# Statistics, squares and slot stores moved between engines in a transformer tower kernel

### What is the reference?

```
h = tok(x)                      # sin/cos features (27 steps) times a weight, f32 accuracy
h = concat(cls_tok, h)          # 4 sequences of 1 + 512 tokens, 192 features
h = h + attn(layernorm(h))
h = h + ffn(layernorm(h))

def attn(x):
    w = x @ w_qkv                                # 12 heads of 64
    logits = sum((w / norm(w, axis=tokens))**2, axis=-1) * temp
    Pi = softmax(logits, axis=tokens)
    dots = einsum(Pi_norm, w * w)
    return (-(w * Pi) / (1 + dots)) @ w_out + b_out

def ffn(x):                                      # 2 shared experts, 8 routed, top 2
    return shared(x).sum / 2 + sum over top 2 of weight * expert(x)
```

### Which lines change?

Four things are moved. The stores of routed slot tiles go from ScalarE's queue to SyncE's: ScalarE no longer waits for the evacuated tile. The statistics of sequences 0 and 1 are taken within the last feature round, one before each of its low parts, so both normalisations come before the rows of the second half are added, and the peak of the expert weights (`over_partitions`) after that. The squares of the first sequence's chunks are taken by VectorE from the copied chunk, with the statistics of sequences 2 and 3 between them; ScalarE only copies. The transposes of sequence 1 go ahead of the first projection on TensorE, and their columns ahead of the first copies on ScalarE.

```diff
@@ sync
+            def store(j, n):
+                sp.wait_ge(s_rye, j + 2)
+                sp.dma_start(slots_y[bass.ds(j * P, P), :], sy[:, n]).then_inc(s_rst[n], 16)
+            for i in range(PEEL + 1):
+                for n in range(2):
+                    store(2 * i + n, n)
             sp.wait_ge(s_ya, B + 2)
             sp.wait_ge(s_exlow, 2 * NE)
             load_gate_up(sh_raw[1], 1, s_shw[1])
             sp.dma_start(sh_dn_sb[1][:], sh_dn[1]).then_inc(s_shw[1], 16)
+            with sp.Fori(PEEL + 1, SLOT_TILES // 2) as i:
+                for n in range(2):
+                    store(2 * i + n, n)
@@ scalar, attention_columns
+                    if b == 0:
+                        nc.scalar.activation(w_sb[:, 0, c], head, ACT.Copy, scale=qkv_down[:]).then_inc(s_qe, 1)
+                        continue
                     nc.scalar.activation(w_sb[:, b % 2, c], head, ACT.Copy, scale=qkv_down[:])
                     nc.scalar.activation(w_sq[:, b % 2, c], head, ACT.Square, scale=qkv_down[:],
                                          accum_out=norm_sq[:, c:c + 1]).then_inc(s_qe, 1)
@@ scalar, after the feature rounds
             norm_columns(0, 0)
+            norm_columns(0, 1)
             attention_columns(0, [0, 1])
...
-            norm_columns(0, 1)
@@ scalar, routed tiles
-            def store(j, n):
-                act.wait_ge(s_rye, j + 2)
-                act.dma_start(slots_y[bass.ds(j * P, P), :], sy[:, n]).then_inc(s_rst[n], 16)
...
                     hidden_columns(2 * i + n - 1, 1 - n)
                     silu(2 * i + n, n)
-                    store(2 * i + n - 1, 1 - n)
                     for p in split_beside(2 * i + n):
                         high_part(p)
@@ vector, feature rounds
                     phases(trip + 1, 0)
+                    if trip == 2 * TRIPLES - 1:
+                        dve.wait_ge(s_hrow, HT_)
+                        dve.wait_ge(s_cls, 16)
+                        deviation_inputs(0, 0)
                     low_features(trip, 1)
+                    if trip == 2 * TRIPLES - 1:
+                        deviation_inputs(0, 1)
                 low_features(trip, 2)
@@ vector, after them
-            dve.wait_ge(s_hrow, HT_)
-            dve.wait_ge(s_cls, 16)
-            deviation_inputs(0, 0)
-            deviation_inputs(0, 1)
+            normalise(0, 0)
+            normalise(0, 1)
+            other_half_rows(1)
             dve.wait_ge(s_norm, NORM_PIECES)
             over_partitions(weight_norms, peak_column, peak_row, peak, s_peak)
-            normalise(0, 0)
-            other_half_rows(1)
...
+            def first_squares(chunks):
+                for c in chunks:
+                    dve.wait_ge(s_qe, c + 1)
+                    last = nc.vector.scalar_tensor_tensor(out=w_sq[:, 0, c], in0=w_sb[:, 0, c], scalar=1.0, in1=w_sb[:, 0, c],
+                                                          op0=ALU.mult, op1=ALU.mult, accum_out=norm_sq[:, c:c + 1])
+                link(last)
             low_columns(0)
-            normalise(0, 1)
             low_columns(1)
             dve.wait_ge(s_hrow, CLS)
             for g in range(2, B):
+                first_squares([2 * g - 4, 2 * g - 3])
                 deviation_inputs(0, g)
+            first_squares([CH - 2, CH - 1])
@@ tensor
             transposed_tokens(0, 0)
+            transposed_tokens(0, 1)
...
             project(0, [0, 1])
             project_class()
-            transposed_tokens(0, 1)
             project(0, range(2, CH))
```

More of the change, by code:

```diff
@@ L857, in _ @@
             silu(1, 1)
-            store(0, 0)
             for p in split_beside(1):
@@ L871, in _ @@
                     silu(2 * i + n, n)
-                    store(2 * i + n - 1, 1 - n)
             hidden_columns(SLOT_TILES - 1, 1)
-            store(SLOT_TILES - 1, 1)
             act.wait_ge(s_rg, SLOT_TILES)
```

### What does the profiler show before the change?

How to read it: one execution, slowest core, us unless ns; L and a number is a source line. 1 busy time by engine, 2 the same in 40 slices (tenths; PEclk the granted TensorE clock), 3 DMA queues, 4 the chain that set the end, 5 groups by cost and what they waited for, 6 DMA issues and landing times.

```text
span 842.4 us, 14366 instructions
## 1 busy us (share of the span) xinstructions
PE 781.1 (93%) x5344; PEld 609.7 (72%) x5345; DVE 529.3 (63%) x974; ACT 410.4 (49%) x552; POOL 116.3 (14%) x140
## 2 busy tenths in 40 slices
PE   3998999999998799979999998899999999998998
PEld 3998999899998366657766755666676666765666
DVE  6699999999998599784297546633333333323343
ACT  4889897888887645413423335422222222221111
POOL 0000000000000011113301110135211111027500
PEclk9999999999999899969999999999999999999999
DMA  9650212021111300506990001411111111113200
GB/s 361 205 170 31 62 31 64 32 65 32 62 36 31 100 1 3 223 1 184 290 217 15 14 24 33 134 35 38 39 33 44 33 39 37 26 32 84 83 23 20
DMA packets 25752, 62.86 MB, mean 75 GB/s; under 512 B 4556, under 2 KB 13024, under 8 KB 25584
## 3 DMA queue, kind: packets, MB, share of 16 engines
q1 hardware_dynamic: 15296, 42.50, 16.9%
q0 software_dynamic: 4224, 10.58, 4.5%
q10 hardware_dynamic: 6192, 9.24, 3.0%
HBM read 54.69 MB, written 7.61 MB: 74 GB/s over the span
## 4 chain that ended last, share of the span: by engine, by line
PE 51%; DVE 27%; ACT 13%; issue 7%; DMA 1%; POOL 1%; ACTq 0%; SPq 0%; DVEq 0%; POOLq 0%
PE ps L1698 14%; PE ps L1586 9%; PE ps L1711 8%; PE ps L1601 6%; DVE split L921 5%; ACT split L642 4%; PE ps L1417 4%; ACT feat L633 4%; DVE feat L914 3%; PE ps L1705 3%; PE ps L1533 3%; DVE ex L1257 3%; ACT feat L632 2%; DVE scratch L1101 2%; DVE wp L1100 2%
## 5 line engine op out<-in xcount | busy, mean ns | idle before, releaser
L1698 PE MATMUL ps<-ex,sx_t 128*128 x600 | 142.6, 379 | 6.0 <-DVE sx_t L1333 3.8
L1434 PE MATMUL ps<-w,split 128*128 (+1 forms) x1536 | 130.3, 246 | 9.6 <-DVE split L921 9.5
L1434 PEld LDWEIGHTS ps<-w,split 128*128 128x128 f16 x1536 | 126.1, 98 | 14.4 <-issue 11.0
L1417 PE MATMUL ps<-w_tok_sb,feat 128*128 (+1 forms) x704 | 119.0, 330 | 13.1 <-ACT feat L633 12.8
L1417 PEld LDWEIGHTS ps<-w_tok_sb,feat 128*128 128x128 f32 x704 | 115.5, 192 | 13.0 <-issue 13.0
L1586 PE MATMUL ps<-x,sh 128*128 128x512 f16 (+2 forms) x600 | 116.4, 337 | 0.0
L1698 PEld LDWEIGHTS ps<-ex,sx_t 128*128 128x128 f16 x600 | 58.3, 98 | 64.8 <-issue 12.4
L1331 DVE TENSOR_SCALAR sx_t<-ps 128x256 f16<-128x256 f32 x40 | 17.0, 425 | 132.3 <-PE ps L1691 132.2
L805 ACT ACTIVATE sh_h<-ps,gu_down 128x512 f32<-128x512 f32 x48 | 33.0, 687 | 119.6 <-PE ps L1586 116.1
L1711 PE MATMUL ps<-ex_dn_sb,hid_t 128*128 x480 | 85.2, 328 | 4.8 <-ACT hid_t L849 4.8
L1264 DVE SCALAR_TENSOR_TENSOR sh_h<-ps,gu_down,sh_h 128x512 f32<-128x512 f32 x48 | 35.8, 749 | 82.5 <-ACT sh_h L805 82.2
(11 more groups left out here) (213 smaller groups left out, 957.4 us busy)
## 6 DMA issues: line engine op xcount, KB each, us to landing
stage<-gu SPq DMA_DIRECT2D x36, 320.0 KB, 3.0
ex_raw<-gu SPq DMA_DIRECT2D x8, 768.0 KB, 21.2
ex_raw<-gu SPq DMA_DIRECT2D x16, 384.0 KB, 23.6
ex_dn_sb<-ex_dn SPq DMA_DIRECT2D x8, 576.0 KB, 8.2
x_sb<-x_t SPq DMA_DIRECT2D x8, 512.0 KB, 7.4
w_tok_sb<-w_tok ACTq DMA_DIRECT2D x1, 4032.0 KB, 17.5
slots_y<-sy ACTq DMA_DIRECT2D x40, 96.0 KB, 1.6
rows_x<-xn POOLq DMA_DIRECT2D x4, 512.0 KB, 6.9
```

The lines of the kernel that those rows point to most:

```text
L1417: ins = mm(ps[:, j, 0:D], feat[slot_][:, which, j * P:(j + 1) * P], flat[:, bass.ds((3 * t + i) * 2 * D + which * D, D)], start=first and ...
L1434: ins = mm(ps[:, j, D:2 * D], split[i - 1][:, low, which, j * P:(j + 1) * P], weights(w_low, which), start=False, stop=last and which == 1 ...
L1698: ins = mm(ps[:, 3 * n + q, :], sx_t[n][:, x, k], ex16[:, bass.ds(e * SPLIT + at_, PIECE)], start=m == 0, stop=m == 4)
```

### How long did it take before?

| what | value |
|---|---|
| median of 3 runs (range) | 844.98 us (844.61 to 845.17) |
| profiled execution, its own time / its span | 844.27 us / 842.4 us |
| busy: PE / DVE / ACT / POOL | 93% / 63% / 49% / 14% of the span |
| five routed tiles with parts of a later expert beside them, first gate product 499.83 to 538.88 us | 39.05 us, 7.81 us a tile |
| two later routed tiles, first gate product 644.39 to 656.86 us | 12.47 us, 6.24 us a tile |
| VectorE's work in one of the five tiles (L1257 3.67, L1331 0.42, L1333 0.42, L1339 1.01, L1344 0.35) | 5.87 us |
| ScalarE's work in one of the five tiles (L821 3.04, L849 0.78, L844 0.90) | 4.72 us |
| VectorE product with accumulation, 128x512 out of SBUF (L1101) | 0.69 us |
| statistics of four tiles of tokens on VectorE (L952 1.13, L957 0.38) | 1.51 us |

### What was expected?

TensorE was taken to bound the routed tiles, but to wait beside the first five. From 844.98 us, 7.2 us for the stores and 0.8 us for the head of attention gave 837.0 us, between 834.8 and 840.0 us.

### Faster or slower?

The kernel now needs 0.88% less time.

The kernel after the change takes 838.10 us (median of 7 runs, 835.29 to 842.17), the kernel before, beside it, 845.32 us (844.61 to 846.90): a ratio of 0.9912, 95% interval 0.9887 to 0.9938, so 7.2 us faster. Run again on another occasion it took 835.64 us against 845.98 us, ratio 0.9872 (0.9852 to 0.9893). The profiled execution after took 838.10 us, with a span of 836.3 us (before: 844.27 and 842.4).

What follows compares the result with a forecast made beforehand.

Steps and rivals of the forecast that it cites:

- 7.7 us of TensorE's idle time beside the five tiles: Beside the first five routed tiles TensorE waits 3.9 us for ScalarE's hidden columns and 3.8 us for VectorE's slot columns.
- The size of the store: Routed tiles: with stores on SyncE's queue, ScalarE's high parts start right behind its silu; 7.2 us counted as gained.
- at best: Five routed tiles fall from 39.05 to about 5 x 6.24 = 31.2 us, TensorE's pace in the later tiles.
- VectorE's small slack: Routed tiles: VectorE keeps 5.87 us of work per tile under TensorE's 6.24 us, so 7.2 us are counted.
- The head of attention: Logits wait for the sums of squares; early statistics and squares moved to VectorE gain 0.8 us in all.
- the statistics bring the normalisations forward: Head of attention: early statistics bring the normalisations forward by more than the 0.3 to 0.5 us they delay low parts.
- The early statistics were to delay VectorE's last two low parts: Head of attention: the early statistics delay the last low parts by some 0.3 to 0.5 us.
- the squares on VectorE were taken to matter: Head of attention: chunks lose ScalarE's second pass; VectorE's products and statistics take about 7.2 us, ending little before 287.12 us.
- TensorE is busy from the five tiles to the end: Behind the five routed tiles TensorE is busy to the end, so the 7.2 us gain reaches it.
- The way to slower: SyncE's stores from the ninth held behind the second shared expert's weights; some 10 us stall gives 847 us; slower 0.04.

### Why was the prediction right, and where its sizes were off?

**The main cause.** The change is faster because ScalarE no longer waits, ahead of two high parts of a later expert's weights, for a tile that VectorE has yet to evacuate. In each of five routed tiles that wait stood in one loop: evacuation, store, high part, low part, slot columns of the next tile. The five tiles fell from 39.05 to 30.32 us, 8.73 us, which is more than the whole gain of 7.2 us. With the stores alone moved to SyncE the stretch took 30.32 us as well; with the head of attention alone changed it took 39.08 us. And with the old kernel's stores left on ScalarE and only put behind the high parts it took 30.32 us too, and the kernel 836.34 us against 846.04 us. So for these tiles it is the order on ScalarE that counts, not which engine issues the store.

The prediction read this from the waits: it counted 7.7 us of TensorE's idle time beside the five tiles and followed both halves back to the evacuated tile. That step held, though 1.2 us of the 7.7 stood ahead of the five tiles and stayed. The Trainium skill says the same of the engine in "TensorE: Matmul & The Clock Gate", section "Architectural detail: the array is 16× 32×32, not 1× 128×128": the queues of ScalarE and VectorE are strictly first in, first out. The trace agrees: in four of the five tiles ScalarE sat idle 3.27 to 3.40 us ahead of high parts that needed nothing of the store.

**The size of the store.** The forecast was 7.2 us: the five tiles were to take 31.2 us "at best", 7.85 us less than before, at the 6.24 us of two later tiles, and a part was taken off for VectorE's small slack. The tiles went below that floor, to 6.06 us each: the later tiles run in a loop and lose some tenths at its turns (TensorE's "issue" waits, 2.3 us in 11 times), and the five are unrolled. The 7.7 us of listed waits are no measure of it: 6.5 us of them stood in the five tiles, and the ten stops there cost 8.73 us. The little slack on VectorE cost nothing: after the change TensorE has no wait for it in the five tiles beyond the 1.2 us ahead of them.

**The head of attention.** The forecast was 0.8 us; from the last token products to the first logits product the profile shows 1.96 us less, and with the head alone changed the kernel took 843.35 us against 846.04 us. The new head is the early statistics, the transposes ahead of the projection and the squares on VectorE. That the statistics bring the normalisations forward held: the first transposes of the normalised tokens start 14.80 us behind the last token products, where they started 15.83 us behind them before, and so in every profile of the new and the old head (to 0.01 us). Two other steps did not hold. The early statistics were to delay VectorE's last two low parts by 0.3 to 0.5 us: the first of them starts 0.29 us later, the last does not (6.50 us behind the token products before and after), and TensorE's products of the split features start 5.23 us behind the token products in both, so no delay reached it. And the squares on VectorE were taken to matter: with them back on ScalarE the stage took 30.20 us instead of 30.29 us. What was missed is TensorE's clock. In three profiles of the old head (the kernel before and two kernels in which only the stores were moved) the granted clock of this stretch was 0.86 and the stage took 32.14 to 32.25 us. With the new head it took 31.49 us in one profile at 0.86, 29.92 to 30.29 us in three at 0.93 (one of them with the squares on ScalarE), and 28.76 us in one at 1.00. These are means over 24 us of the clock's two levels, 1.2 and 2.4 GHz. At a like clock the new order is worth about 0.7 us, near the forecast, by that one profile; the rest is the clock. TensorE's pauses ahead of the projection were 2.52 and 0.80 us before and 1.49 and 0.86 us after, as the transposes of the next sequence now stand there; that this is what raises the clock was not tried by itself, and as the same program also had 0.86, the order alone does not settle it. The cause stays open. The Trainium skill's "TensorE: Matmul & The Clock Gate", section "What's actually happening", says that the gate follows how busy the engine has lately been; the trace fits that in so far as the lower level stands right behind those pauses in every profile that has it.

**What the sum left out.** The prediction held that TensorE is busy from the five tiles to the end, so that the gain reaches the end. It is not: after the last routed tile the rows are gathered behind the last store, TensorE waits for them, and that path did not shorten with the rest. The first gathered rows in use and TensorE's wait, before:

```profile
763.95 1.41 DVE L1385 SCALAR_TENSOR_TENSOR h_res<-gat,weight,h_res 128x192 f32<-128x192 f32 x4 [6.34 <-DMA gat<-slots_y,slot]
...
766.20 2.50 PE L1601 MATMUL ps<-sh_dn,sh_h 128*128 128x192 f32 x8 [3.18 <-DVE sh_h L1264]
```

The path from the last evacuated tile to them, after:

```profile
742.80 0.36 DVE L1361 COPY sy<-ps 128x192 f32<-128x192 f32 x1 [5.64 <-PE ps L1728]
...
743.35 0.33 SPq L523 DMA_DIRECT2D slots_y<-sy  x1
...
745.76 0.94 POOL L622 DMA_INDIRECT gat<-slots_y,slot  x1 [28.15 <-DMA slots_y<-sy]
...
757.12 1.41 DVE L1402 SCALAR_TENSOR_TENSOR h_res<-gat,weight,h_res 128x192 f32<-128x192 f32 x4 [7.29 <-DMA gat<-slots_y,slot]
...
759.37 2.93 PE L1618 MATMUL ps<-sh_dn,sh_h 128*128 128x192 f32 x8 [4.13 <-DVE sh_h L1281]
```

From the start of the last evacuation to the gathered rows it took 14.32 us, before (749.77 to 763.95) 14.18 us. TensorE's wait there was 3.18 us in the kernel before and is 4.13 us now: without the store on ScalarE, TensorE's second shared expert starts some 0.8 us sooner and then waits 0.95 us longer for the first gathered rows. So what the last store's move saved was given back at the gathers; with the stores kept on ScalarE this wait stayed at 3.2 to 3.3 us. Behind the longer wait the clock was lower too, 0.75 against 0.83 over the next 10 us, and the next group of down products began 6.01 us after the first instead of 5.24 us, which is the 0.7 us lost from there to the end.

**The way to slower.** The prediction's strongest way to a slower kernel was that SyncE's stores from the ninth on would be held behind the load of the second shared expert's weights, for a stall of some 10 us. It did not come: that load was issued from 544.41 to 546.71 us, between the eighth store and the ninth (550.24 us); the stores landed after 1.6 to 5.0 us (1.6 to 8.9 us before), and TensorE has no wait there.

**The whole.** The forecast of 837.0 us lay 1.1 us below the measured 838.10 us: the five tiles and the head gave 10.7 us in the profile, where 8.0 were forecast; a start that came 2.98 us later and some 1.6 us in the stages behind the five tiles took 4.6 us back, which makes the 6.1 us between the two spans. That the forecast comes so near is in part luck: a gain 2.7 us too small and losses of 4.6 us that it did not have nearly cancel. Of the 1.6 us, 0.7 are in the later tiles, where the kernel with the head alone changed lost as much, so they are not the stores'. The start lies ahead of everything that the change does to the computation. Of its 2.98 us, 1.47 are the longer first wait for the tokens; the other 1.5 came in the feature rounds behind it, where the kernel with only the order on ScalarE changed lost 1.0 as well. The start was later in each of the four profiles with SyncE's stores, and the runs of such kernels spread more (835.29 to 842.17 us here, 837.17 to 844.98 us with the stores alone) than those with ScalarE's stores: behind the high parts 835.76 to 837.36 us, and 833.24 to 834.74 us with the new head, in four runs each; ahead of them, with the head alone changed, 840.81 to 845.46 us in nine. Whether SyncE's longer program causes that is not shown. With the old head, run side by side, the stores behind the high parts on ScalarE gave 836.34 us and the stores on SyncE 840.37 us, a difference clear of the noise; with the new head the two gave 834.33 and 835.64 us, with overlapping intervals.

### What carries over to other kernels?

On an engine that runs in program order, look at what stands behind an instruction that waits: a store that waits for another engine delays all work behind it, and that can close a loop over several engines that none of them fills. Moving the waiting instruction behind the independent work shortened the five tiles as much as giving it to another engine (30.32 us either way), and the whole kernel by no less (9.7 us against 5.7 us with the old head). The Trainium skill's "DMA: Bandwidth & Descriptors", section "Issuing engines are not separate DMA queues", says that issuing from several engines saves only the time to start the transfer; the runs here bear that out for the transfer (0.35 us to issue on ScalarE and 0.33 us on SyncE; from either the data landed after 1.6 us in the median), while the wait ahead of it was what cost 8.73 us.

### What did the runs show of the hardware?

- With one program of the head, TensorE's granted clock in the same 24 us was 0.86, 0.93 or 1.00 from run to run, and the stage took 31.49, 29.92 to 30.29, or 28.76 us. A difference of 2 us in such a stage needs more than one profile.
- After waits of like length for the gathered rows, the clock did not fall alike. Behind a wait of 3.18 us (the kernel before) the next group of down products began 5.24 us after the first, behind one of 3.27 us (stores on ScalarE behind the high parts) 3.57 us after it, near the undisturbed 3.46 us; the granted clock over the 10 us from the first was 0.83 and 1.00.
- The waits listed for TensorE were less than the stops cost it: in the five tiles 6.5 us of listed waits in ten stops went, at a granted clock of 1.00 before and after, and 8.73 us were gained.
- The first load of the tokens, issued 1.21 to 1.22 us into the span, held VectorE for 6.06 to 9.62 us over eight profiles.
